# A fused two-layer gated cross-attention block: the mLSTM gate product in 16 passes, and the start of the first stage rearranged

## The diff under test

The gate weights are placed in one stationary block, the high parts in columns 0 to 63 and the low parts in 64 to 127, and it meets the high and the low part of the activations: 16 passes per batch instead of 24 (low·low is summed too). The low rows of the result (64 to 127) come out on other partitions; ScalarE copies them, with the biases added, into `g_low`, and VectorE adds them to the rows 0 to 15 and 32 to 47, where ScalarE wrote the input gate's row and VectorE the forget gate's before. The stage for constants is gone: its memsets and selects stand at the head of `phase1` on GpSimd, its two loads behind the first context load in SyncE's queue, its tanh ahead of ScalarE's first work there. In the piece ahead of the windows, VectorE makes the rows of batch 0 right behind `value_write`, with the low parts of the key weights after the first of them, and those of the value weights, the layer norm of batch 1 and `x_shifts(1)` behind the gate rows; ScalarE's high part of the value weights moves likewise behind the gate's logarithm.

```diff
--- before.py
+++ after.py
@@ -106,40 +106,6 @@
                         pool.sem_clear(range(a, b + 1))
 
 
-def constants(core):
-
...
-        @block.gpsimd
-        def _(pool):
-            pool.memset(core.ident[:], 0.0).then_inc(zeroed, 1)
-            pool.memset(core.ident_bf[:], 0.0).then_inc(zeroed, 1)
-            pool.memset(core.ones[:], 1.0)
-            pool.memset(core.neg_half[:], -0.5)
-            pool.wait_ge(zeroed, 2)
-            for m in (core.ident, core.ident_bf):
-                pool.affine_select(out=m[:], in_=m[:], compare_op=ALU.not_equal, fill=1.0,
-                                   base=0, pattern=[[-1, P]], channel_multiplier=1).then_inc(made, 1)
-
-        @block.scalar
-        def _(act):
-            act.wait_ge(loaded, 32)
-            act.activation(core.gate[:], raw[:], ACT.Tanh).then_inc(made, 1)
-
-
-
-
-
...
@@ -158,11 +124,11 @@
     with ExitStack() as ph:
         sb = lambda name, shape, dt=F32: core.sb(ph, name, shape, dt)
         w = {
-            "wg_hi": core.wg[:, 0], "wg_lo": core.wg[:, 1],
+            "wg": core.wg[:, 0],
 
             "wkv_hi": core.pool32_r[:, 0:2 * EC, :].rearrange("p (g c) n -> p g c n", g=2),
             "wkv_lo": core.pool32_r[:, 2 * EC:4 * EC, :].rearrange("p (g c) n -> p g c n", g=2),
-            "b_i": sb("b_i", [P, 1]), "b_f": sb("b_f", [P, 1]),
+            "b_g": sb("b_g", [P, 1]),
             "w_qk": sb("w_qk", [HD, 1]), "ln_g": core.ln_g,
             "sel": sb("sel", [96, NH, P], BF16),
             "ms": sb("ms", [96, 2, S], BF16), "stack": sb("stack", [P, S]),
@@ -170,6 +136,8 @@
         }
         ctx_in = sb("ctx_in", [P, 2, TPB, E])
         xln = sb("xln", [P, TPB, E])
+        gate_raw = sb("gate_raw", [P, 4])
+        g_low = nc.alloc_sbuf_tensor_at("gate_low", [P, S], F32, offset=core.wg_at + 2 * EC * P * 4)
         stats, mv = sb("stats", [P, TPB, 6]), sb("mv", [P, TPB, 2])
         veps, rstd = sb("veps", [P, TPB]), sb("rstd", [P, TPB])
 
@@ -245,7 +213,7 @@
...
@@ -298,8 +266,11 @@
             for g, name in enumerate(("L0_xattn_Wi", "L0_xattn_Wf")):
                 sp.dma_start(wg_in[:, :, g, :], t[name].rearrange("(c p) n -> p c n", p=P)).then_inc(s["wg_in"], 16)
             load_ctx(0)
-            sp.dma_start(w["b_i"][0:NH, :], t["L0_xattn_bi"].rearrange("(n a) -> n a", a=1)).then_inc(s["b_in"], 16)
-            sp.dma_start(w["b_f"][32:32 + NH, :], t["L0_xattn_bf"].rearrange("(n a) -> n a", a=1)).then_inc(s["b_in"], 16)
+            sp.dma_start(gate_raw[:, 0:2], t["g_xattn"].rearrange("(a n) -> a n", a=1).to_broadcast([P, 2])).then_inc(s["gate_in"], 16)
+            sp.dma_start(gate_raw[:, 2:4], t["g_ffn"].rearrange("(a n) -> a n", a=1).to_broadcast([P, 2])).then_inc(s["gate_in"], 16)
+            sp.wait_ge(s["zeroed"], 1)
+            sp.dma_start(w["b_g"][0:NH, :], t["L0_xattn_bi"].rearrange("(n a) -> n a", a=1)).then_inc(s["b_in"], 16)
+            sp.dma_start(w["b_g"][32:32 + NH, :], t["L0_xattn_bf"].rearrange("(n a) -> n a", a=1)).then_inc(s["b_in"], 16)
             for g, name in enumerate(("L1_xattn_Wk", "L1_xattn_Wv")):
                 sp.dma_start(wkv_in[:, g, :, :], t[name].rearrange("(c p) n -> p c n", p=P)).then_inc(s["wkv_in"], 16)
...
@@ -336,6 +307,7 @@
                             store(b)
                 else:
                     sp.wait_ge(s["gates"], B)
+                    sp.wait_ge(s["i_used"], B)
                     for i in range(2):
                         sp.wait_ge(s[f"w_st{i}"], 16 * NC // 2)
                     for g in range(2):
@@ -393,7 +365,9 @@
 
                 gc.start(NG * b)
                 dve.wait_ge(s["gates"], b + 1)
-                gc.link(dve.tensor_scalar(f_pre[:], psR[p][32:32 + NH, 0:S], w["b_f"][32:32 + NH, :], None, ALU.add))
+                dve.wait_ge(s["g_lows"], b + 1)
+                gc.link(dve.tensor_tensor(f_pre[:], psR[p][32:32 + NH, 0:S], g_low[32:32 + NH, :], ALU.add))
+                dve.tensor_tensor(i_pre[:], psR[p][0:NH, 0:S], g_low[0:NH, :], ALU.add).then_inc(s["i_used"], 1)
                 dve.scalar_tensor_tensor(out=l_abs[:], in0=f_pre[:], scalar=-1.0, in1=f_pre[:], op0=ALU.mult,
                                          op1=ALU.min).then_inc(s["g_abs"], 1)
 
@@ -548,16 +522,17 @@
                 dve.tensor_tensor(wgq[:, EC:2 * EC, 0:2, 0:NH], wg_in[:, EC:2 * EC, :, :], wg_in[:, 2 * EC:3 * EC, :, :],
                                   ALU.add).then_inc(s["padded"], 1)
                 dve.wait_ge(s["w_hi"], 1)
-                dve.tensor_tensor(w["wg_lo"][:], wg_pad, w["wg_hi"][:].bitcast(F32), ALU.subtract).then_inc(s["w_lo"], 1)
-
-            def kv_weights():
-                for g in range(2):
-                    dve.wait_ge(s["w_hi"], 2 + g)
-                    dve.tensor_tensor(w["wkv_lo"][:, g], wkv_in[:, g], w["wkv_hi"][:, g].bitcast(F32), ALU.subtract
-                                      ).then_inc(s["w_lo"], 1)
+                dve.tensor_tensor(w["wg"][:, :, P // 2:], wg_pad[:, :, 0:P // 2], w["wg"][:, :, 0:P // 2].bitcast(F32), ALU.subtract
+                                  ).then_inc(s["w_lo"], 1)
+
+            def kv_weights(g):
+                dve.wait_ge(s["w_hi"], 2 + g)
+                dve.tensor_tensor(w["wkv_lo"][:, g], wkv_in[:, g], w["wkv_hi"][:, g].bitcast(F32), ALU.subtract
+                                  ).then_inc(s["w_lo"], 1)
 
             def vectors():
                 dve.wait_ge(s["norm_w_in"], 48)
+                dve.wait_ge(s["gate_ok"], 1)
                 dve.tensor_tensor(w["w_qk"][:], norm_w[:, 0:1], norm_w[:, 1:2], ALU.mult).then_inc(s["w_vec"], 1)
 
                 dve.tensor_scalar(w["ln_g"][:], w["ln_g"][:], core.gate[:, 0:1], None, ALU.mult).then_inc(s["w_vec"], 1)
@@ -570,16 +545,16 @@
             dve.wait_ge(s["zeroed"], 2)
             value_centre(0, 0)
             value_write(0, 0)
-            kv_weights()
-            dve.wait_ge(s["b_in"], 32)
             dve.wait_ge(s["zeroed"], 4)
             gate_rows(0, 0)
-            layer_norm(1)
+            kv_weights(0)
             scan_sums(0)
             scan_maxima(0)
-            x_shifts(1)
             gate_stack(0)
             gate_parts(0, 0)
+            kv_weights(1)
+            layer_norm(1)
+            x_shifts(1)
             vectors()
 
             all_windows(window)
@@ -657,7 +632,16 @@
                     for c in pass_chunks(b, j, SHIFT_AT, NJ):
                         weight_int(c)
 
+            pool.memset(core.ones[:], 1.0)
+            pool.memset(core.neg_half[:], -0.5)
+            pool.memset(w["b_g"][:], 0.0)
+            pool.memset(core.ident[:], 0.0).then_inc(s["c_zeroed"], 1)
+            pool.memset(core.ident_bf[:], 0.0).then_inc(s["c_zeroed"], 1)
             pool.memset(wg_pad, 0.0).then_inc(s["zeroed"], 1)
+            pool.wait_ge(s["c_zeroed"], 2)
+            for m in (core.ident, core.ident_bf):
+                pool.affine_select(out=m[:], in_=m[:], compare_op=ALU.not_equal, fill=1.0,
+                                   base=0, pattern=[[-1, P]], channel_multiplier=1).then_inc(s["c_made"], 1)
             ln_power(0)
             pool.memset(w["stack"][:], 0.0)
             pool.memset(w["ones_row"][:], 1.0)
@@ -707,12 +691,13 @@
                 act.wait_ge(s["k_ms"], min(b + 2, B))
                 act.activation(h_sq, h_raw[:, p, :, :, 0:DH].rearrange("p t h d -> p (t h) d"), ACT.Square).then_inc(s["h_sq"], 1)
 
-            def i_copy(b, p):
+            def gate_lows(b, p):
 
                 act.wait_ge(s["gates"], b + 1)
                 if not (isinstance(b, int) and b == 0):
-                    act.wait_ge(s["stack_rdy"], b)
-                act.activation(i_pre[:], psR[p][0:NH, 0:S], ACT.Identity, bias=w["b_i"][0:NH, :]).then_inc(s["i_used"], 1)
+                    act.wait_ge(s["i_used"], b)
+                act.activation(g_low[0:P // 2, :], psR[p][P // 2:, 0:S], ACT.Identity, bias=w["b_g"][0:P // 2, :]
+                               ).then_inc(s["g_lows"], 1)
 
             def gate_log(b):
                 act.wait_ge(s["g_abs"], b + 1)
@@ -810,7 +795,7 @@
                     if k == 3:
                         kv_copy(b, p, 2)
                     if nxt and k == 6:
-                        i_copy(n, q)
+                        gate_lows(n, q)
                     if nxt and k == 7:
                         gate_log(n)
                     if k == 9:
@@ -834,19 +819,21 @@
                     for c in pass_chunks(b, k, ROUND_AT, NH):
                         weight_round(c)
 
+            act.wait_ge(s["gate_in"], 32)
+            act.activation(core.gate[:], gate_raw[:], ACT.Tanh).then_inc(s["gate_ok"], 1)
             act.preload_act_table_set("natural_log_exp_and_others")
             for j in range(TPB):
                 normalised(0, j)
             act.wait_ge(s["padded"], 2)
-            act.activation(w["wg_hi"][:], wg_pad, ACT.Copy).then_inc(s["w_hi"], 1)
```

(28 more changed lines are left out.)

## The computation

```python
# x, ctx: (8, 256, 512); tanh gates g_xattn, g_ffn: (2,)
x = x + tanh(g_xattn[0]) * mlstm(layernorm(x), ctx, ctx, Wi, bi, Wf, bf, ln_scale)   # first stage
x = x + tanh(g_ffn[0]) * bitlinear_ffn(layernorm(x), w1, w2, w3)
x = x + tanh(g_xattn[1]) * cross_attention(layernorm(x), ctx, Wq, Wk, Wv, Wo, q_norm_w, k_norm_w)
x = x + tanh(g_ffn[1]) * bit_plane_linear(layernorm(x), ...)

def mlstm(q, k, v, ...):            # 16 heads of 32
    xx = concat([q, k, v])          # here k = v = ctx
    ig = (xx @ Wi + bi).transpose(0, 2, 1)[..., None]     # Wi, Wf: (1536, 16)
    fg = (xx @ Wf + bf).transpose(0, 2, 1)[..., None]
    log_f_cum = cumsum(log_sigmoid(fg))                   # along the 256 positions
    log_D = tril(log_f_cum[t] - log_f_cum[s]) + ig
    D = exp(log_D - max(log_D))
    C = (q @ k.T / sqrt(32)) * D
    h = C / (max(|sum(C)|, exp(-max(log_D))) + 1e-6) @ v
    return head_norm(h) * ln_scale
```

## Baseline

| | |
|---|---|
| time before, three runs | 1240.39, 1245.92, 1246.14 us (median 1245.92) |
| the profiled execution: its own time, its span | 1243.93 us, 1242.2 us |
| mean granted TensorE clock | 0.990 of full speed |
| busy share of the span | TensorE 95%, weight load 76%, VectorE 73%, ScalarE 61%, GpSimd 50% |
| first instruction of the feed-forward stage | 342.04 us |

### One profiled run, no edit

One profiled execution on the slowest core, in us unless ns is written; L12 is line 12 of the kernel. 1 busy time (PEld: TensorE's weight loads), 2 busy tenths in 40 slices (PEclk: granted clock), 3 DMA queues, 4 the chain that ended last, 5 costly groups with the idle time before them and its releaser, 6 DMA issues.

```text
span 1242.2 us, 21965 instructions
## 1 busy us (share of the span) xinstructions
PE 1179.8 (95%) x7135; PEld 940.6 (76%) x7153; DVE 905.9 (73%) x1826; ACT 761.1 (61%) x1769; POOL 620.1 (50%) x612
## 2 busy tenths in 40 slices
PE   3899999999958999989999999999999999999997
PEld 3788888888823444458888888888888888888886
DVE  5679888888378999889866776676667666766753
ACT  4687777775358988877655554554555445545541
POOL 4223788878478787453433433343344344433431
PEclk9999999999979999999999999999999999999999
DMA  6466254443294775543010011011100100101000
GB/s 186 169 232 209 85 189 144 154 136 111 69 194 107 226 224 133 136 110 128 30 47 22 27 38 30 23 32 38 38 23 24 46 21 25 38 30 38 1 18 17
DMA packets 117704, 110.21 MB, mean 89 GB/s; under 512 B 67456, under 2 KB 82304, under 8 KB 117376
## 3 DMA queue, kind: packets, MB, share of 16 engines
q1 hardware_dynamic: 117632, 109.30, 29.8%
HBM read 70.48 MB, written 24.12 MB: 76 GB/s over the span
## 4 chain that ended last, share of the span: by engine, by line
PE 53%; ACT 7%; DVE 7%; issue 3%; SPq 1%; POOL 1%; DMA 1%; ACTq 0%; DVEq 0%; POOLq 0%
PE bank L2203 45%; PE bank L2248 4%; ACT f_h L1430 2%; DVE f_h L1205 2%; PE bank L2229 2%; DVE f_hmax L1211 1%; ACT planes L1435 1%; ACT f_sil L1418 1%; ACT f_sil L1424 1%; SPq L1125 1%; ACT pr L2098 1%; ACT f_y L1404 1%; DVE f_stats L1181 1%; PE bank L2286 1%; PE bank L2212 1%
## 5 line engine op out<-in xcount | busy, mean ns | idle before, releaser
L2098 ACT ACTIVATE pr<-bank,s_nbias,q_scale 128x256 f32<-128x256 f32 x256 | 141.2, 561 | 133.0 <-DVE s_nbias L1810 132.3
L1998 POOL TENSOR_TENSOR pr<-pr,p_rden 128x512 f32<-128x512 f32 x64 | 99.0, 1547 | 191.2 <-DVE p_rden L1814 191.2
L1987 POOL TENSOR_TENSOR q_sq<-q_raw 128x512 f32<-128x512 f32 x64 | 68.2, 1066 | 151.0 <-ACT q_raw L2086 151.0
L1822 DVE TENSOR_TENSOR pT_lo<-bank,pT_hi 128x512 fp32r<-128x512 f32 x128 | 82.5, 686 | 62.4 <-ACT pT_hi L2107 62.3
L440 DVE SCALAR_TENSOR_TENSOR D<-bank,D 128x384 f32<-128x384 f32 x128 | 70.2, 553 | 62.4 <-PE bank L963 53.7
L2203 PE MATMUL bank<-wo_hi,oT_hi 128*128 128x512 f32 x256 | 103.4, 404 | 0.0
L2203 PE MATMUL bank<-pool_r,a_xT_hi 128*128 128x512 f32 x256 | 100.9, 394 | 0.0
L2203 PE MATMUL bank<-wo_hi,oT_lo 128*128 128x512 f32 x256 | 100.2, 391 | 0.0
L2086 ACT ACTIVATE q_raw<-bank 128x512 f32<-128x512 f32 x64 | 38.3, 598 | 100.9 <-PE bank L2203 100.4
L2203 PE MATMUL bank<-wo_lo,oT_hi 128*128 128x512 f32 x256 | 99.8, 390 | 0.0
L1994 POOL TENSOR_TENSOR q_scale<-q_me,neg_half 128x4 f32<-128x4 f32 x64 | 65.0, 1015 | 68.4 <-DVE q_me L1793 68.4
(11 more groups left out here) (304 smaller groups left out, 3728.7 us busy)
## 6 DMA issues: line engine op xcount, KB each, us to landing
w_stage<-in_L_ffn_w SPq DMA_DIRECT2D x48, 512.0 KB, 3.9
w_int_scratch<-w_stage_int SPq DMA_DIRECT2D x24, 256.0 KB, 2.4
x_res<-in_x SPq DMA_DIRECT2D x8, 512.0 KB, 6.3
ctx_in<-in_ctx SPq DMA_DIRECT2D x8, 512.0 KB, 5.9
kT_scratch<-kT_out SPq DMA_DIRECT2D x8, 512.0 KB, 3.5
v_scratch<-v_out SPq DMA_DIRECT2D x8, 512.0 KB, 4.7
planes<-in_L_ffn_pweight SPq DMA_DIRECT2D x16, 256.0 KB, 3.2
planes<-in_L_ffn_nweight SPq DMA_DIRECT2D x16, 256.0 KB, 3.7
```

The lines of the kernel that those rows point to most:

```text
L1822: dve.tensor_tensor(pT_lo[:, j, :], psP[j][:], pT_hi[:, j, :].bitcast(F32), ALU.subtract).then_inc(s["p_lo"], 1)
L1987: pool.tensor_tensor(q_sq[:], q_raw[:], q_raw[:], ALU.mult).then_inc(s["q_sq"], 1)
L1998: pool.tensor_tensor(pr[:, GH // 2:], pr[:, GH // 2:], rden[:, GH // 2:].unsqueeze(2).to_broadcast([P, GH // 2, S]), ALU.mult).then_inc(s[ ...
L2098: last = act.activation(pr[:, h, :], psS[h // 2][:, (h % 2) * S:(h % 2 + 1) * S], ACT.Exp, bias=nbias[:, h:h + 1], scale=q_scale[:, p, h:h ...
```

## Measured

Run time went up by 2.6%.

The changed kernel took 1277.77 us (median; 1245.03 us for the kernel before), a ratio of 1.0258 with a 95% interval of 1.0216 to 1.0301: slower, where 1235.7 us was forecast. A ratio leaves out an execution that is over 1.5% above the fastest of its kernel, here one of 1320.05 us at a mean clock of 0.921, where the other three had 0.956 to 0.958. The profiled execution took 1277.64 us with a span of 1275.9 us, 33.7 us more than before.

The account below looks back on a forecast made before the run. TensorE was taken as the limit of the first-stage windows at full clock; 6.2 us from fewer passes and 4.0 us from the start made 10.2 us of gain, hence 1235.7 us, range 1229 to 1241 us.

Parts of the forecast that it names:

- The step that failed: First-stage windows: TensorE is the limit at full clock, so fewer passes gain 6.7 us, less 0.5 taken back: 6.2 us.
- The strongest way to a slower time: Start and windows: late small loads and feed-forward weights, hop delaying each window by over 0.96 us; about 1249 us.
- The price of a pass at full clock: Gate passes in first-stage windows: 0.12 us each, so eight fewer save 0.96 us per batch, 6.7 us over seven.
- The start: Ahead of the windows: earlier x load 0.8 us, value-weight low parts moved 2.24, batch 1 layer norm 1; together 4.0 us.
- the eight passes saved for batch 0: Ahead of the windows: batch 0's saved gate passes are hidden behind VectorE, so no gain was counted for them.
- The added hop: First-stage windows: ScalarE's copy ahead of VectorE's rows and one more short VectorE operation; 0.5 us taken back.

Follow-up runs that it names:

- the first four experiments: Eight gate passes left out of the kernel before, 1295.75 us; changed kernel with 24 passes, 1241.28; with useless passes in gate steps, 1241.52; with them elsewhere, 1262.77.

## Looking back

### Why the prediction was wrong

**The cause.** The changed kernel is 2.6% slower because TensorE's granted clock falls to half (1.2 of 2.4 GHz) several times in the windows of the first stage: a mean of 0.88 over 330 us, against 1.00 over 297 us before. The clock falls because the steps with the gate passes now hold too little matrix work. With eight of the 24 passes per batch left out of the kernel before (its gates then lack the low-weight term) and nothing else changed, the kernel took 1279 to 1318 us against 1244.5 us; with eight passes that compute nothing put into the gate steps of the changed kernel it took 1241.5 us, at full clock in the windows. The runs show that it is these passes in these steps; what it is about the thin work that lets the clock fall they do not show.

**The step that failed** is the first one: TensorE is the limit at full clock, so work taken from it shortens the window, by 6.2 us in all. The prediction took the clock of 1.00 in the windows as given and priced the passes by it. It was held up by the very work that was removed, and in place of 6.2 us of gain the end of the first stage came 33.2 us later. The kernel had a hint of it: in its last window, where no gate passes are left, TensorE runs products of no use in these same steps and in steps 9 to 15 (`filler` in the code); what those are worth no run here shows. The strongest way to a slower time was missed as well: it named late loads and the hop and came to 1249 us, and had no clock in it.

**The price of a pass at full clock was right.** Passes follow each other every 0.12 us, and where the clock stayed full two windows became 0.75 and 0.99 us shorter, where 0.96 us had been forecast. A first-order account closes with it: about 79 us at half clock cost at most half of that, 40 us; two new waits of 2.2 us add 4.4; 1.6 to 3 us for the start and 5 to 7 us for the passes come off, and an estimated 34 to 37 us remain, where the span grew by 33.7.

**The start** was forecast at 4.0 us and brought less: with the new start and the old 24 passes the kernel took 1241.3 us, ratio 0.9974 (0.9946 to 1.0002), about 3 us less, and its trace shows 1.6 us of that at the end of the first stage. The load of x was issued 3.85 us sooner, of which the normalised rows kept 0.41 (0.8 forecast), as ScalarE waited for the residual scales behind the context load and then for its table (1.28 us). The changed kernel's first scores started at 34.94 instead of 38.82 us. Only half of these 3.88 us are the new start's: with it and 24 passes they started at 36.81 us. So the step that held the eight passes saved for batch 0 to be hidden behind VectorE was wrong at this place: with 24 passes VectorE waited 2.75 us for TensorE ahead of the gate rows, which began at 24.42 us, and with 16 passes they began at 23.29 us. Most of the gain went again right behind: the layer norm of batch 1 now comes last, and the next transposes, which waited 2.85 us for its rows, began at 38.70 us, 2.1 us sooner than before (40.83); TensorE then ran at half clock from 37 to 45 us, where the kernel before had full clock (its half clock had come from 26 to 34 us). Among the gate passes of the first window the changed kernel was 0.55 us ahead (51.49 against 52.04 us), and with 24 passes 0.44 us (51.60 us).

**The added hop** was priced at 0.5 us and cost nothing that shows: with it and the filling passes the kernel took 1241.5 us, without it and with 24 passes 1241.3 us, both at full clock in the windows.

**A second new cost was not foreseen.** With fewer passes the engines meet in another order. VectorE's clip of the weights, 0.87 us when it starts 0.29 us ahead of GpSimd's product, took 2.88 us when it started 0.04 us behind, and TensorE waited 2.2 us in two windows. Two of the three falls of the clock in the profile follow such a wait by 2 us or so, and these two make up some 61 of the 79 us at half clock. Still the wait is not needed for the loss: the first fall came in the fourth window with no wait over 0.52 us ahead of it in any window, and with the product cut to four columns (the output then lacks the scales), so that no wait was over 0.86 us, the kernel still took 1265.5 us, with a mean clock of 0.88 in the 325 us of its windows, about as much half clock as with the waits. The wait is itself a result of the fewer passes: it came with them alone in the kernel before, and was gone with the filling passes. Whether such a wait would drop the clock with 24 passes is open; a delay put on VectorE in the kernel before did not produce the wait.

**Where the work stands counts.** The same eight passes of no use put into steps 9 and 12 of 16 instead of 3 to 5, ahead of 512-column work, left the clock falling, in the gate steps and once outside them (1253 to 1274 us in four executions). That is less than the 1273 to 1320 us of the changed kernel, so work elsewhere in the window helps in part. The Trainium skill, page "TensorE: Matmul & The Clock Gate", Part 1, says that the clock is gated by how busy the array has lately been and that the full rate is released by activity; the runs agree in that fewer passes lost it and filling passes held it. Its section "HAM oscillation — how this bites in real kernels" puts such falls down to waits between groups of matmuls; here no wait over 0.52 us stood in the windows before the first fall, so thin work with hardly a gap is enough, and the measurement decides.

### What to carry to other kernels

Where TensorE is busy all the time but with narrow products (few rows, few columns, small transposes), ask before taking passes away whether they are what holds the granted clock. The busy share in the trace did not tell: it was 98% in the windows before and 97% after, at 1.00 and 0.88 of the clock. The cheapest test is to leave the passes out and look at the granted clock, stretch by stretch. Whether the saved passes would pay if other useful work moved into the same steps was not tried; passes of no use there only brought the old time back. When a change shifts engines by some tenths of a microsecond, look also for pairs of VectorE and GpSimd operations that start close together.

### What the runs showed of the hardware that was not expected

- The half clock lasts long though TensorE shows busy throughout: in the changed kernel about 17, 10 and 51 us, the last with 52.00 of 52.00 us busy.
- The first fall in the windows came at 163 us in the changed kernel, at 53 us in the kernel before without eight passes, at 173 us with filling passes elsewhere and at 87 us with the product cut, and the time spreads with the falls: 1279 to 1318 us in four executions of one kernel, where the kernel with filling passes in the gate steps stayed within 1240 to 1244 us in ten.
- The kernel before is not quite free of it: one of its 19 executions beside the first four experiments took 1257.87 us at a mean clock of 0.976, the others 1239.8 to 1246.8 us at 0.985 to 0.991.
- One operation of VectorE, the same 128x1024 clip, took 0.66 to 2.89 us, by what GpSimd had under way.
